# Compact band tables, a reordered load queue and an earlier turn of batch 1 in an eight-core audio tower

## Chip, cores and metric

The kernel runs on all 8 cores of one Trainium2 chip. Each core computes 4 of the 32 batches, with no exchange between cores. The metric is the device time in microseconds (us) of the slowest core. PE is TensorE, DVE is VectorE, ACT is ScalarE, POOL is GpSimd, SP is the engine that issues most DMAs; PEld are PE's weight loads.

## The reference

```python
def reference(x, L0_tok_h0, L0_attn_W, L0_attn_b, L0_ffn_w1, ...):     # x: (32, 256, 256)
    h = _L0_tok_ref(x, L0_tok_h0)          # two low-pass wavelet steps along time: 256 -> 131 -> 69 tokens
    h = h + _L0_attn_ref(_layernorm(h, axis=-1), L0_attn_W, L0_attn_b)     # 16 heads of 16, causal, no output matrix
    h = h + _L0_ffn_ref(_layernorm(h, axis=-1), L0_ffn_w1, ...)
    return h
...
        h = bit_linear(x, w1)              # 8-bit rows times ternary weights; weight scale 1 / mean(abs(w1))
        h = depthwise_conv1d(h.transpose(0, 2, 1), conv_w, conv_b)
        h = jax.nn.silu(h.transpose(0, 2, 1))
        return bit_linear(h, w2)
```

## The kernel before, in words

The program is written by hand, one instruction list for each engine, with semaphores between them; every engine works its list strictly in order. The names j and unit count batches (0 to 3 of a core) and halves of the heads of a batch (unit = 2 j + m).

**Loads.** SP issues, in order: `fb` (band tables, 66 rows of 704 numbers), x of batches 0 to 3, `wqk`, `big` (causal mask and value bias), `wv`, `w1`, `w2` (L202 to L209). ACT issues `small` (identity, head mask, biases; L570).

**Token stage.** PE runs 8 matmuls on a constant (`keep_clock`, L223, 512 columns each) while it waits for `fb`, multiplies the two band tables into one 256 x 69 operator (L390, a contraction over 66 rows), ACT copies that to `TT` (L574), and `tokens(j)` (L229) multiplies it with x of batch j into bank j.

**First norm and projections.** DVE takes the statistics of bank j (`first_stats`, L662 to L666), POOL the power -0.5 (`root`, L922), DVE the shift -mean * rstd (`first_shift`, L680), ACT writes the normalised `xn` (`first_norm`, L478). PE turns it (`turn_xn`, L238), ACT copies the turned tile to `xT` (L483), and `project(pair, n)` (L247) makes the queries (n = 0, 2) and keys (n = 1, 3) of two batches; `keep_qk` (ACT, L490) moves them out of PSUM with their bias.

**Scores.** `fill(unit)` spreads q over a block-diagonal `qblk`: units 0 and 1 on DVE (L691), 2 to 7 on POOL (L950). `scores(unit)` (L273 and L275) adds the mask and q times k into bank 2 or 3. So it needs that bank free, which `add_bias` (DVE, L685, token plus value bias into `yb`) sees to: `add_bias(2)` before `scores(0)`, `add_bias(3)` before `scores(1)`. Then come largest, shift, turn, exponentials, values and the FFN, which the change leaves as they are, but for `absolute` (DVE, L742), the sum of absolute values of half of `w1`.

**Orders around the change** (before). PE: 8 x L223, L390, L223, `tokens` 0, 1, 2, 3, 2 x L223, `turn_xn(0)`, L223, `turn_xn(1)`, L223, `project(0, 0..3)`, `turn_xn(2)`, `turn_xn(3)`, `scores(0)`, `scores(1)`, `project(1, 0..3)`. DVE: two memsets, the copy of the identity into `rows` (L829, L831), stats 0, 1, shift 0, stats 2, shift 1, stats 3, shifts 2 and 3, causal cast (L841), `add_bias(2)`, `fill(0)`, `add_bias(3)`, `fill(1)`, `add_bias(0)`, `add_bias(1)`, `absolute`, `largest(0)`. ACT: table load, TT copy, norms 0 and 1, copies of the turned 0 and 1, norms 2 and 3, `keep_qk(0, 0..3)`.

Of the kernel before, what the change touches and what calls it, by code (L numbers as in the profile page):

```python
# [6 lines left out]
BF16 = mybir.dt.bfloat16  # L7
ALU = mybir.AluOpType
# [31 lines left out]
TAP1, TAP2, PADDED = 2 * L1, HALF1 - 1, 4 * L1  # L40
BANDS = 704
PW = B // 2 * T
BY_DVE = 2
WARM = 8
GROUPS = ((0, 2), (2, 4))
# [8 lines left out]
def build(nc, x, bands, early, late, wqkT, wvT, w1T, w2T, out):  # L54
    with ExitStack() as ctx:
        def sb(name, shape, dt=F32):
            return ctx.enter_context(nc.sbuf_tensor(name, shape, dt))

        def sem(name):
            return ctx.enter_context(nc.semaphore(name))  # L60


        fb = sb("fb", [HALF1, BANDS])
        f1 = fb[:, 0:2 * N].rearrange("p (b n) -> p b n", n=N)
        f2 = fb[:, 2 * N:2 * N + 2 * T].rearrange("p (b t) -> p b t", t=T)
        TT = sb("TT", [P, 2, T])
# [3 lines left out]
        idf = small[:, IDENT:IDENT + P]  # L70
        wqk = sb("wqk", [P, CK, 2 * C])
        wv = sb("wv", [P, CK, C])
# [71 lines left out]
        c_taps, c_early, c_late = sem("c_taps"), sem("c_early"), sem("c_late")  # L144
        c_wqk, c_wv, c_w1, c_w2 = sem("c_wqk"), sem("c_wv"), sem("c_w1"), sem("c_w2")
        x_in = [sem(f"x_in{j}") for j in range(B)]
        out_saved = sem("out_saved")

        c_fill, c_half, c_cast, c_v = sem("c_fill"), sem("c_half"), sem("c_cast"), sem("c_v")
        TT_pe, TT_done = sem("TT_pe"), sem("TT_done")  # L150
# [49 lines left out]
        @block.sync  # L200
        def _(sp):
            sp.dma_start(fb[:], bands).then_inc(c_taps, 16)  # L202
            for j in range(B):
                sp.dma_start(xin[:, j], x[j].rearrange("(p c) d -> p c d", c=2)).then_inc(x_in[j], 16)
            sp.dma_start(wqk[:], wqkT.rearrange("(c p) n -> p c n", p=P)).then_inc(c_wqk, 16)
            sp.dma_start(big[:], late).then_inc(c_late, 16)
            sp.dma_start(wv[:], wvT.rearrange("(c p) n -> p c n", p=P)).then_inc(c_wv, 16)
            sp.dma_start(w1[:], w1T.rearrange("(c p) n -> p c n", p=P)).then_inc(c_w1, 16)
            sp.dma_start(w2[:], w2T.rearrange("(c p) n -> p c n", p=P)).then_inc(c_w2, 16)  # L209
            sp.wait_ge(res_first, 2)  # L210
            save(sp, 0, 2, slice(0, MAIN))
            sp.wait_ge(res_done, 1)
            save(sp, 2, 3, slice(0, MAIN))
            sp.wait_ge(res_done, 2)
            save(sp, 2, 4, slice(MAIN, T))
            sp.wait_ge(out_saved, 16 * SAVES)

        @block.tensor
        def _(pe):
            def keep_clock(n, at):  # L220

                for _ in range(n):
                    pe.matmul(bank[at], idle[:].broadcast_to((P, P)), idle[:].broadcast_to((P, 512)), start=True, stop=True, skip_group_check=True)  # L223

            def tokens(j):

                pe.wait_ge(x_in[j], 16)
                for c in range(2):
                    mm = pe.matmul(bank[j][0:T, 0:C], TT[:, c], xin[:, j, c], start=c == 0, stop=c == 1)  # L229
                mm.then_inc(y_pe, 1)  # L230

            def turn_xn(j):

                pe.wait_ge(xn_done, j + 1)
                if j >= 2:
                    pe.wait_ge((q_kept, k_kept)[j % 2], 1)
                for c in range(CK):
                    mm = pe.transpose(bank[4 + j][:, c * T:(c + 1) * T], xn[:, j, c * P:(c + 1) * P], idf[0:T, 0:T])  # L238
                mm.then_inc(xT_pe, 1)

            def project(pair, n):

                at, tokens = (n % 2) * C + (n // 2) * P, slice(pair * PW, (pair + 1) * PW)
                if pair:
                    pe.wait_ge((q_kept, k_kept)[n % 2], n // 2 + 1)
                for c in range(CK):
                    mm = pe.matmul(bank[(6, 7, 4, 5)[n]][:, 0:PW], wqk[:, c, at:at + P], xT[:, c, tokens], start=c == 0, stop=c == 1)  # L247
                mm.then_inc(qk_pe, 1)
# [409 lines left out]
        def _(dve):  # L658
# [160 lines left out]
            def result(j):  # L819
# [208 lines left out]
```

## Time and profile before

| what | us |
|---|---|
| median of 3 runs (lowest, highest) | 76.58 (76.56, 76.75) |
| the profiled execution, its own time | 76.43 |
| span of its slowest core (core 1) | 74.5 |
| spans of the other seven cores | 72.7 to 73.3 |
| busy on core 1: PE, DVE, ACT, POOL | 65.7, 52.0, 36.9, 25.2 |

The span runs from the first to the last instruction of a core. The profile page and the trace are of the slowest core, unless another is named. A busy PE includes the constant matmuls of `keep_clock`, 16.6 us of its 65.7.

### The profile page before, as it was taken

What the parts mean: (1) busy time and instruction counts of PE and PEld (TensorE: products, weight loads), DVE (VectorE), ACT (ScalarE), POOL (GpSimd) and SP (SyncE); (2) the same over time, 40 slices, a digit from 0 to 9 for tenths busy, and PEclk for the clock granted to TensorE, in tenths of its full rate; (3) what the DMA queues carried; (4) which work ended last, traced back from release to release, by engine and by line L of the source; (5) the groups of instructions that cost most, each with busy time, mean ns of one, the idle gap of its engine ahead of it and who ended that gap; (6) DMA issues with size and microseconds to landing.
All of it is one profiled execution on the core that took longest, in us unless ns stands there. A gap on an engine that the chain in (4) does not pass through costs nothing.

```text
span 74.5 us, 1500 instructions; the slowest of 8 cores (72.7 to 74.5 us)
## 1 busy us (share of the span) xinstructions
PE 65.7 (88%) x546; PEld 49.4 (66%) x546; DVE 52.0 (70%) x150; ACT 36.9 (49%) x83; POOL 25.2 (34%) x40
## 2 busy tenths in 40 slices
PE   4999999899999999999999999959889989578620
PEld 2385564899968889889678667827677665165500
DVE  1040267599900557799997599999987999999740
ACT  3401007960629972453099637997869873204000
POOL 7800036295498000302032035143222125902500
PEclk9999999999999999999999999999999999999999
DMA  1899999982000000000000000000000000000033
GB/s 14 270 134 273 295 303 315 353 315 83 0 0 0 0 0 9 0 0 4 0 0 9 0 4 0 0 0 0 0 9 0 0 0 0 0 0 0 1 75 76
DMA packets 3137, 4.74 MB, mean 64 GB/s; under 512 B 229, under 2 KB 2041, under 8 KB 3131
## 3 DMA queue, kind: packets, MB, share of 16 engines
q1 hardware_dynamic: 2892, 4.49, 21.1%
q10 hardware_dynamic: 239, 0.16, 0.9%
q8 instruction: 4, 0.07, 0.3%
q14 instruction: 2, 0.02, 0.1%
HBM read 4.37 MB, written 0.28 MB: 62 GB/s over the span
## 4 chain that ended last, share of the span: by engine, by line
PE 59%; DVE 29%; issue 4%; ACT 3%; POOL 1%; DVEq 1%
PE pair L275 14%; PE pair L223 7%; PE pair L229 7%; PE pair L247 5%; PE pair L290 5%; PE pair L255 5%; DVE sl L774 4%; PE pair L345 3%; DVE hq L817 3%; PE pair L303 3%; PE pair L273 3%; DVE sl L778 2%; PE pair L390 2%; DVE sl L788 2%; DVE u L810 2%
## 5 line engine op out<-in xcount | busy, mean ns | idle before, releaser
L223 PE MATMUL pair<-idle 128*128 128x512 bf16 x48 | 16.6, 428 | 0.9 <-DVE idle L825 0.9
L345 PE MATMUL pair<-xdT,w 128*128 128x138 f32 x64 | 10.8, 291 | 1.8 <-DVE sl L778 0.9
L275 PE MATMUL pair<-k,qblk 128*128 128x69 f32 x80 | 12.3, 288 | 0.0
L345 PEld LDWEIGHTS pair<-xdT,w 128*128 128x128 f32 x64 | 9.3, 190 | 4.0 <-DVE sl L778 2.3
L275 PEld LDWEIGHTS pair<-k,qblk 128*128 128x128 f32 x80 | 11.6, 192 | 0.0
L950 POOL TENSOR_TENSOR qblk<-q,small 128x552 f32<-128x552 f32 x6 | 7.5, 1274 | 3.2 <-ACT q L490 3.2
L697 DVE TENSOR_REDUCE mx<-pair 128x5 f32<-128x345 f32 x8 | 4.1, 510 | 5.8 <-PE pair L275 5.8
L529 ACT ACTIVATE sl<-pair,small,taps_w 128x138 f32<-128x138 f32 x16 | 7.2, 461 | 1.6 <-PE pair L345 1.6
L273 PE MATMUL pair<-causal,rows 69*128 69x69 bf16 x40 | 7.9, 198 | 0.0
L223 PEld LDWEIGHTS pair<-idle 128*128 128x128 bf16 x48 | 4.9, 107 | 4.3 <-issue 1.6
L958 POOL TENSOR_TENSOR h<-att,yb 69x256 f32<-69x256 f32 x4 | 2.9, 722 | 13.3 <-DVE att L714 13.2
L503 ACT ACTIVATE pT<-pair 69x552 f32<-69x552 f32 x8 | 5.0, 623 | 4.3 <-PE pair L290 4.3
L290 PE MATMUL pair<-small,sc 128*69 128x128 f32 (+1 forms) x40 | 6.3, 270 | 0.2 <-DVE sc L705 0.2
L290 PEld LDWEIGHTS pair<-small,sc 128*69 128x69 f32 (+1 forms) x40 | 4.6, 140 | 2.0 <-issue 1.3
L273 PEld LDWEIGHTS pair<-causal,rows 69*128 69x128 bf16 x40 | 5.6, 141 | 0.4
L774 DVE SCALAR_TENSOR_TENSOR sl<-pair,taps_w,sl 128x136 f32<-128x136 f32 x16 | 5.2, 350 | 0.8 <-ACT tap L538 0.8
L930 POOL TENSOR_TENSOR sl<-sl,tap 128x136 f32<-128x136 f32 x7 | 3.2, 451 | 7.4 <-DVE sl L774 7.4
L373 PE MATMUL pair<-w2q,hq 128*69 128x256 bf16 x32 | 4.4, 276 | 1.0 <-DVE hq L817 0.9
L229 PE MATMUL pair<-xin,TT 128*69 128x256 f32 x16 | 5.1, 487 | 0.0
L662 DVE BATCH_NORM_STATS2 y_st<-pair 69x6 f32<-69x256 f32 x4 | 1.7, 427 | 4.6 <-PE pair L229 4.6
L922 POOL TENSOR_TENSOR h_rs<-h_ve,half 69x1 f32<-69x1 f32 x4 | 2.2, 544 | 7.7 <-DVE h_ve L666 7.7
L922 POOL TENSOR_TENSOR y_rs<-y_ve,half 69x1 f32<-69x1 f32 x4 | 2.2, 547 | 7.6 <-DVE y_ve L666 7.6
(92 smaller groups left out, 124.3 us busy)
## 6 DMA issues: line engine op xcount, KB each, us to landing
xin<-in_x SPq DMA_DIRECT2D x4, 256.0 KB, 6.4
w<-in_w1T SPq DMA_DIRECT2D x1, 1024.0 KB, 11.1
w<-in_w2T SPq DMA_DIRECT2D x1, 1024.0 KB, 12.8
wqk<-in_wqkT SPq DMA_DIRECT2D x1, 512.0 KB, 7.9
wv<-in_wvT SPq DMA_DIRECT2D x1, 256.0 KB, 8.4
fb<-in_bands SPq DMA_DIRECT2D x1, 181.5 KB
big<-in_late SPq DMA_DIRECT2D x1, 162.5 KB, 7.8
out<-res SPq DMA_DIRECT2D x1, 128.0 KB
```

The lines of the kernel that those rows point to most:

```text
L223: pe.matmul(bank[at], idle[:].broadcast_to((P, P)), idle[:].broadcast_to((P, 512)), start=True, stop=True, skip_group_check=True)
L229: mm = pe.matmul(bank[j][0:T, 0:C], TT[:, c], xin[:, j, c], start=c == 0, stop=c == 1)
L273: pe.matmul(bk[:, c * T:(c + 1) * T], rows[:, c * P:(c + 1) * P], causal[:], start=c == 0, stop=False, skip_group_check=True)
L275: mm = pe.matmul(bk[:, c * T:(c + 1) * T], qblk[:, m, j, c * P:(c + 1) * P], k[:, m, tok(j)], start=False, stop=c == QC - 1, skip_group_ch ...
L290: mm = pe.transpose(flat[0:T, c * P:c * P + n], sc[0:n, unit % 2, c], idf[0:n, 0:n])
L345: mm = pe.matmul(bank[FFN_BANKS[n % len(FFN_BANKS)]][:, 0:width(g)], w1[:, c, m * P:(m + 1) * P], xdT[:, c, toks(g)], start=c == 0, stop=c ...
L373: mm = pe.matmul(bank[OUT_BANKS[j]][0:T, 0:C], hq[:, m, tok(j)], w2q[:, m], start=m == 0, stop=m == FK - 1)
L503: act.activation(pT[:, unit % 2], pair[2 + unit % 2][0:T].rearrange("p a n -> p (a n)")[:, 0:FLAT], ACT.Exp).then_inc(p_done, 1)
L529: act.activation(sl[:, SLOTS[g][m], toks(g)], bank[FFN_BANKS[n % len(FFN_BANKS)]][:, 0:width(g)], ACT.Identity, bias=small[:, CB + m:CB + ...
L774: dve.scalar_tensor_tensor(out=c[:, :, 1:T], in0=h[:, :, 0:T - 1], scalar=taps_w[:, 3 * m:3 * m + 1], in1=c[:, :, 1:T], op0=ALU.mult, op1= ...
L922: pool.tensor_tensor(rs[:, j:j + 1], ve[:, j:j + 1], half[:, j:j + 1], ALU.pow).then_inc(done, 1)
L950: pool.tensor_tensor(qblk[:, m, j, 0:FLAT].rearrange("p (h t) -> p h t", t=T), q[:, m, tok(j)].unsqueeze(1).broadcast_to((P, HT, T)), smal ...
```

## The change

The bands are stored without the second shifted copy of the first table (396 numbers per row in place of 704) and in a tile of 128 rows, of which DVE sets rows 64 to 127 to zero first; SP loads rows 0 to 63 and ACT rows 64 and 65, so L390 contracts over 128 rows. `small` moves to SP behind x of batch 1, `wqk` is loaded in two halves. The constant matmuls read a constant that is there from the start and are 7. The copy of the identity into `rows` moves from DVE to ACT. Batch 1 is normalised by DVE alone, without its shift. On PE `tokens(3)` moves behind `turn_xn(1)`; on DVE statistics 2 and 3 move behind batch 1's norm, and `absolute` moves behind `shift(1)`; on ACT norms 2 and 3 mix with `keep_qk`.

```diff
-BANDS = 704
+BANDS = N + 2 + 2 * T
+UNPADDED = 64
-WARM = 8
+WARM = 7
...
-        fb = sb("fb", [HALF1, BANDS])
-        f1 = fb[:, 0:2 * N].rearrange("p (b n) -> p b n", n=N)
+        fb = sb("fb", [P, BANDS])
+        f1 = fb[:, 0:N + 2]
...
-            sp.dma_start(fb[:], bands).then_inc(c_taps, 16)
-            for j in range(B):
+            sp.dma_start(fb[0:UNPADDED], bands[0:UNPADDED]).then_inc(c_taps, 16)
+            for j in range(2):
                 sp.dma_start(xin[:, j], x[j].rearrange("(p c) d -> p c d", c=2)).then_inc(x_in[j], 16)
-            sp.dma_start(wqk[:], wqkT.rearrange("(c p) n -> p c n", p=P)).then_inc(c_wqk, 16)
+            sp.dma_start(small[:], early).then_inc(c_early, 16)
+            for j in range(2, B):
+                sp.dma_start(xin[:, j], x[j].rearrange("(p c) d -> p c d", c=2)).then_inc(x_in[j], 16)
+            for m in range(NT):
+                sp.dma_start(wqk[:, m], wqkT[:, m].rearrange("p (c n) -> p c n", c=CK)).then_inc(c_wqk[m], 16)
...
-                pe.wait_ge(xn_done, j + 1)
+                if j == 1:
+                    pe.wait_ge(xn_dve, 1)
+                else:
+                    pe.wait_ge(xn_done, (1, 0, 2, 3)[j])
...
-            pe.wait_ge(c_fill, 1)
             keep_clock(WARM, 6)
-            pe.wait_ge(c_taps, 16)
+            pe.wait_ge(c_taps, 32)
...
-            for j in range(B):
-                tokens(j)
+            tokens(0)
+            tokens(1)
+            keep_clock(2, 6)
+            tokens(2)
             pe.wait_ge(c_early, 16)
-            keep_clock(2, 6)
             turn_xn(0)
             keep_clock(1, 6)
             turn_xn(1)
-            keep_clock(1, 6)
-            pe.wait_ge(c_wqk, 16)
+            tokens(3)
             pe.wait_ge(xT_done, 2)
...
-            act.dma_start(small[:], early).then_inc(c_early, 16)
-            act.wait_ge(c_fill, 2)
+            act.wait_ge(c_pad, 1)
+            act.dma_start(fb[UNPADDED:HALF1], bands[UNPADDED:HALF1]).then_inc(c_taps, 16)
+            act.wait_ge(c_fill, 1)
...
+            act.copy(rows[:, 0:9 * T].rearrange("p (n t) -> p n t", t=T), idf[0:T, 0:T].unsqueeze(1).broadcast_to((T, 9, T))).then_inc(c_cast, 1)
+            act.copy(rows[:, 9 * T:10 * T], idf[0:T, 0:T]).then_inc(c_cast, 1)
             first_norm(0)
-            first_norm(1)
             keep_xT(0)
             keep_xT(1)
             first_norm(2)
+            keep_qk(0, 0)
+            keep_qk(0, 1)
             first_norm(3)
-            for n in range(4):
-                keep_qk(0, n)
+            keep_qk(0, 2)
+            keep_qk(0, 3)
...
-            dve.memset(idle[:], 1.0).then_inc(c_fill, 1)
+            dve.memset(fb[UNPADDED:P], 0.0).then_inc(c_pad, 1)
             dve.memset(ones[:], 1.0).then_inc(c_fill, 1)
-            dve.wait_ge(c_early, 16)
-            dve.tensor_copy(rows[:, 0:9 * T].rearrange("p (n t) -> p n t", t=T),
-                            idf[0:T, 0:T].unsqueeze(1).broadcast_to((T, 9, T))).then_inc(c_cast, 1)
-            dve.tensor_copy(rows[:, 9 * T:10 * T], idf[0:T, 0:T]).then_inc(c_cast, 1)
             first_stats(0)
             first_stats(1)
             first_shift(0)
+            dve.wait_ge(y_rstd, 2)
+            dve.tensor_scalar(xn[:, 1], bank[1][0:T, 0:C], y_mv[:, 1, 0:1], y_rs[:, 1:2], ALU.subtract, ALU.mult).then_inc(xn_dve, 1)
             first_stats(2)
-            first_shift(1)
             first_stats(3)
             first_shift(2)
             first_shift(3)
             dve.wait_ge(c_late, 16)
-            dve.tensor_copy(causal[:], big[0:T, CAUSAL:CAUSAL + T]).then_inc(c_cast, 1)
-            add_bias(2, 3)
+            dve.tensor_copy(causal[:], big[0:T, CAUSAL:CAUSAL + T]).then_inc(c_causal, 1)
+            add_bias(2, 2)
             fill(0)
-            add_bias(3, 4)
+            add_bias(3, 3)
             fill(1)
-            add_bias(0, 4)
-            add_bias(1, 4)
-            absolute()
+            add_bias(0, 3)
+            add_bias(1, 3)
             largest(0)
             shift(0)
             largest(1)
             shift(1)
+            absolute()
```

## Rows read from the trace of the kernel before

**Rows 1.** Cores: span and mean granted TensorE clock of the slowest.

```profile
core 1: 74.5 us, clock 1.000
```

**Rows 2.** The chain that ended last on core 1: start us, us, what.

```profile
0.94 3.60 PE pair L223 x8
...
6.80 5.02 PE pair L229 x16
...
13.39 2.12 PE pair L247 x16
```

**Rows 3.** Busy time by stretch, core 1: PE, PEld, DVE, ACT, POOL, PEclk, DMA share, GB/s.

```profile
8.00:12.00 4.00, 4.00 (x16) 2.41 (x15) 2.48 (x12) 0.59 (x2) 1.20 (x3) 1.00 1.02 301
...
22.00:40.00 18.00, 17.86 (x221) 15.35 (x220) 12.49 (x34) 10.82 (x19) 4.06 (x6) 1.00 0.01 2
```

**Rows 4.** Timeline, PE's weight loads, core 1: start, us, line op [idle before].

```profile
8.08 0.24 PEld L229 LDWEIGHTS pair<-xin,TT 128*69 128x69 f32 x1 [0.18 <-DMA xin<-in_x]
8.51 0.24 PEld L229 LDWEIGHTS pair<-xin,TT 128*69 128x69 f32 x1 [0.19 <-issue]
...
9.36 2.01 PEld L229 LDWEIGHTS pair<-xin,TT 128*69 128x69 f32 x9 [0.18 <-issue]
```

**Rows 5.** Timeline of core 0: the bands' matmuls, a constant one, batch 1's statistics.

```profile
4.32 1.86 PE L390 MATMUL pair<-fb 66*128 66x138 f32 x8
6.03 0.38 PE L223 MATMUL pair<-idle 128*128 128x512 bf16 x1
...
8.53 0.43 DVE L662 BATCH_NORM_STATS2 y_st<-pair 69x6 f32<-69x256 f32 x1
```

**Rows 6.** Timeline of core 1: DVE's first two instructions.

```profile
0.82 0.06 DVE L825 MEMSET idle<- 128x1 bf16 x1 [0.82 <-PEq L1022]
0.88 0.17 DVE L826 MEMSET ones<- 128x128 f32 x1
```

**Rows 7.** DMA issues: tile, queue, size, median us from issue to landing.

```profile
small<-in_early ACTq DMA_DIRECT2D x1, 86.0 KB, 3.0
```

**Rows 8.** Timeline of core 1: batch 1 from its statistics to its turn.

```profile
10.13 0.43 DVE L662 BATCH_NORM_STATS2 y_st<-pair 69x6 f32<-69x256 f32 x1 [0.55 <-PE pair L229]
...
11.04 0.55 POOL L922 TENSOR_TENSOR y_rs<-y_ve,half 69x1 f32<-69x1 f32 x1 [0.82 <-DVE y_ve L666]
...
11.97 0.56 ACT L478 ACTIVATE xn<-pair,y_sh,y_rs 69x256 f32<-69x256 f32 x1 [0.23 <-DVE y_sh L680]
...
12.59 0.34 PE L238 MATMUL pair<-small,xn 69*128 69x69 f32 x2
```

**Rows 9.** Timeline of core 1: the way to the first two score units.

```profile
11.86 0.43 DVE L662 BATCH_NORM_STATS2 y_st<-pair 69x6 f32<-69x256 f32 x1
...
13.47 0.18 DVE L841 CAST causal<-big 69x69 bf16<-69x69 f32 x1
13.73 0.42 DVE L685 TENSOR_TENSOR yb<-pair,big 69x256 f32<-69x256 f32 x1
14.13 0.38 ACT L490 ACTIVATE q<-pair,small 128x138 f32<-128x138 f32 x1
14.54 0.73 DVE L691 TENSOR_TENSOR qblk<-q,small 128x552 f32<-128x552 f32 x1 [0.39 <-ACT q L490]
...
15.19 0.41 DVE L685 TENSOR_TENSOR yb<-pair,big 69x256 f32<-69x256 f32 x1
...
15.59 0.20 PE L273 MATMUL pair<-causal,rows 69*128 69x69 bf16 x1
...
17.02 0.20 PE L273 MATMUL pair<-causal,rows 69*128 69x69 bf16 x1
```

**Rows 10.** Timeline of core 1: the two engines' fills against each other.

```profile
14.66 1.58 POOL L950 TENSOR_TENSOR qblk<-q,small 128x552 f32<-128x552 f32 x1 [1.35 <-ACT q L490]
15.53 1.31 DVE L691 TENSOR_TENSOR qblk<-q,small 128x552 f32<-128x552 f32 x1
...
19.62 1.11 POOL L950 TENSOR_TENSOR qblk<-q,small 128x552 f32<-128x552 f32 x1 [1.81 <-ACT q L490]
```

More of the change, by code:

```diff
@@ L60, in sem @@
             return ctx.enter_context(nc.semaphore(name))
-        fb = sb("fb", [HALF1, BANDS])
-        f1 = fb[:, 0:2 * N].rearrange("p (b n) -> p b n", n=N)
-        f2 = fb[:, 2 * N:2 * N + 2 * T].rearrange("p (b t) -> p b t", t=T)
+        fb = sb("fb", [P, BANDS])
+        f1 = fb[:, 0:N + 2]
+        f2 = fb[:, N + 2:BANDS].rearrange("p (b t) -> p b t", t=T)
         TT = sb("TT", [P, 2, T])
@@ L70, in build @@
         idf = small[:, IDENT:IDENT + P]
-        wqk = sb("wqk", [P, CK, 2 * C])
+        wqk = sb("wqk", [P, NT, CK, 2 * P])
         wv = sb("wv", [P, CK, C])
@@ L78, in build @@
         ones = sb("ones", [P, P])
-        idle = sb("idle", [P, 1], BF16)
         half = sb("half", [T, B])
@@ L144, in build @@
         c_taps, c_early, c_late = sem("c_taps"), sem("c_early"), sem("c_late")
-        c_wqk, c_wv, c_w1, c_w2 = sem("c_wqk"), sem("c_wv"), sem("c_w1"), sem("c_w2")
+        c_wqk, c_wv, c_w1, c_w2 = [sem(f"c_wqk{m}") for m in range(NT)], sem("c_wv"), sem("c_w1"), sem("c_w2")
         x_in = [sem(f"x_in{j}") for j in range(B)]
         out_saved = sem("out_saved")
-        c_fill, c_half, c_cast, c_v = sem("c_fill"), sem("c_half"), sem("c_cast"), sem("c_v")
+        c_pad, c_fill, c_half, c_cast, c_causal, c_v = sem("c_pad"), sem("c_fill"), sem("c_half"), sem("c_cast"), sem("c_causal"), sem("c_v")
         TT_pe, TT_done = sem("TT_pe"), sem("TT_done")
@@ L154, in build @@
         y_pe, y_shift, y_stat, y_mean = sem("y_pe"), sem("y_shift"), sem("y_stat"), sem("y_mean")
-        y_var, y_rstd, xn_done, y_bias = sem("y_var"), sem("y_rstd"), sem("xn_done"), sem("y_bias")
+        y_var, y_rstd, xn_done, xn_dve, y_bias = sem("y_var"), sem("y_rstd"), sem("xn_done"), sem("xn_dve"), sem("y_bias")
         xT_pe, xT_done, qk_pe, q_kept, k_kept = sem("xT_pe"), sem("xT_done"), sem("qk_pe"), sem("q_kept"), sem("k_kept")
@@ L222, in keep_clock @@
                 for _ in range(n):
-                    pe.matmul(bank[at], idle[:].broadcast_to((P, P)), idle[:].broadcast_to((P, 512)), start=True, stop=True, skip_group_check=True)
+                    pe.matmul(bank[at], nc.const_aps.tensor(1.0, (P, P), BF16), nc.const_aps.tensor(1.0, (P, 512), BF16), start=True,
+                              stop=True, skip_group_check=True)
             def tokens(j):
@@ L241, in project @@
             def project(pair, n):
-                at, tokens = (n % 2) * C + (n // 2) * P, slice(pair * PW, (pair + 1) * PW)
+                at, tokens = n % 2 * P, slice(pair * PW, (pair + 1) * PW)
+                if pair == 0 and n % 2 == 0:
+                    pe.wait_ge(c_wqk[n // 2], 16)
                 if pair:
@@ L246, in project @@
                 for c in range(CK):
-                    mm = pe.matmul(bank[(6, 7, 4, 5)[n]][:, 0:PW], wqk[:, c, at:at + P], xT[:, c, tokens], start=c == 0, stop=c == 1)
+                    mm = pe.matmul(bank[(6, 7, 4, 5)[n]][:, 0:PW], wqk[:, n // 2, c, at:at + P], xT[:, c, tokens], start=c == 0, stop=c == 1)
                 mm.then_inc(qk_pe, 1)
@@ L382, in sum_weights @@
                 pe.matmul(bank[1][:, 0:4], ones[:], wsum[:].rearrange("p i h -> p (i h)"), start=True, stop=True).then_inc(w_sum, 1)
-            pe.wait_ge(c_fill, 1)
             keep_clock(WARM, 6)
-            pe.wait_ge(c_taps, 16)
+            pe.wait_ge(c_taps, 32)
             for c in range(2):
                 for b in range(2):
-                    mm = pe.matmul(bank[7][:, c * 2 * T:(c + 1) * 2 * T], f1[:, b, c:N:2], f2[:, b].unsqueeze(1).broadcast_to((HALF1, 2, T)),
+                    mm = pe.matmul(bank[7][:, c * 2 * T:(c + 1) * 2 * T], f1[:, 2 * b + c:2 * b + c + N - 1:2], f2[:, b].unsqueeze(1).broadcast_to((P, 2, T)),
                                    start=b == 0, stop=b == 1)
@@ L408, in _ @@
             turn_xn(3)
-            pe.wait_ge(c_cast, 3)
+            pe.wait_ge(c_cast, 2)
+            pe.wait_ge(c_causal, 1)
             scores(0)
@@ L475, in first_norm @@
             def first_norm(j):
-                act.wait_ge(y_shift, j + 1)
+                act.wait_ge(y_shift, j + 1 if j == 0 else j)
                 act.activation(xn[:, j], bank[j][0:T, 0:C], ACT.Identity, bias=y_sh[:, j:j + 1], scale=y_rs[:, j:j + 1]).then_inc(xn_done, 1)
@@ L1006 @@
     bands = np.zeros((HALF1, BANDS), np.float32)
-    bands[:, :2 * N] = taps[0, TAP1 + TAPS - 2 - 2 * L1 + 4 * at + 2 * rows + np.arange(N)].reshape(HALF1, 2 * N)
-    bands[:, 2 * N:2 * N + 2 * T] = taps[1 + rows, TAP2 - (HALF1 - 1) + at + np.arange(T)].reshape(HALF1, 2 * T)
+    bands[:, :N + 2] = taps[0, TAP1 + TAPS - 2 - 2 * L1 + 4 * at[:, 0] + np.arange(N + 2)]
+    bands[:, N + 2:] = taps[1 + rows, TAP2 - (HALF1 - 1) + at + np.arange(T)].reshape(HALF1, 2 * T)
     bqk = b[:2 * C].reshape(2, NT, P).transpose(2, 1, 0).reshape(P, 4)
@@ L1015 @@
         "late": np.concatenate([causal, np.broadcast_to(b[2 * C:], (P, C))], 1),
-        "wqkT": wT[:, :2 * C], "wvT": wT[:, 2 * C:],
+        "wqkT": wT[:, :2 * C].reshape(CK, P, 2, NT, P).transpose(1, 3, 0, 2, 4).reshape(P, NT, CK * 2 * P), "wvT": wT[:, 2 * C:],
         "w1T": np.asarray(L0_ffn_w1).T, "w2T": np.asarray(L0_ffn_w2).T,
```

## The prediction

> **What bounds the kernel now.** I read the cores first: the time is that of core 1, 74.5 us at a mean granted clock of 1.000 [rows 1], while the other seven end at 72.7 to 73.3. Next the chain that ended last on core 1: up to 39 us it is PE almost alone, first the constant matmuls, then the tokens (L229, 5.02 us), a short passage through ACT, and the projections (L247) [rows 2]. The busy times by stretch agree: between 22 and 40 us PE is busy for 17.86 of 18.00 us [rows 3]. So what moves the start of PE's solid stretch, `project(0)` at 13.39 now, moves the end by as much, unless PE stalls behind it.
>
> Why core 1 is late is seen in its weight loads. Those of the token matmuls start 0.43 us apart (8.08, 8.51); from 9.36 on nine take 2.01 us, 0.22 each [rows 4]. Each feeds the same matmul, so this is the lower level of the clock, 1.2 GHz, and then the higher, 2.4. On core 0 the constant matmul at 6.03 takes 0.38 us [rows 5], less than the 0.45 that each of the eight at the start has (3.60 / 8), so core 0 is at 2.4 by then. Yet PE of core 1 had run without a gap since 0.94 [rows 2]. In the early work of both, what isn't a matmul over all 128 rows is L390, over 66. When the clock rises differs from core to core, and the latest of eight sets the time.
>
> I measure from S, the start of batch 1's statistics on DVE: 10.13 on core 1 [rows 8], 8.53 on core 0 [rows 5]. On core 1 `scores(0)` begins at 15.59 = S + 5.46 and `scores(1)` at 17.02 = S + 6.89, right behind it [rows 9].
>
> **S in the new kernel.** One constant matmul less is 0.43 us; without the wait for a memset (which itself starts at 0.82 [rows 6]) PE can start at about 0.8 in place of 0.94 [rows 2]. L390 moves from 4.32 to 3.75, if the bands are there. They come in two pieces now. The two rows that ACT loads wait for DVE's memset of 396 columns: 128 columns take 0.17 us [rows 6], so about 0.5, and they are issued at 1.35. `small`, 128 rows, lands 3.0 us behind its issue [rows 7]; as upper end that gives 4.35, the lower is no delay, 3.75. Two rows are far less than 128, so I take 3.8. Behind L390 core 0 needs 8.53 - 4.32 = 4.21 us to S [rows 5]: S = 8.0, for a core whose clock rises as core 0's did. The latest of eight lies between that and core 1's course moved up by 0.6 us, 9.5. With 128 rows in L390 nothing early sets it apart from matmuls under which cores did rise, so I stay near the lower end and let two token matmuls run at half pace (0.43 us): S = 8.4.
>
> The other limit is x of batch 1, for which core 1 waited until 8.08 [rows 4]. Ahead of it go 66 x 396 numbers in place of 66 x 704, 79 KB less, and `small`, 86 KB [rows 7], goes behind: 165 KB, at 301 GB/s [rows 3] some 0.55 us. So it lands at 7.5 at the latest, `tokens(1)` takes 4 x 0.22 us and its reader starts 0.25 later: S = 8.65 at most. The forecast keeps 7.9 to 8.7.
>
> **From S to the scores.** Batch 1's power ends at S + 1.46 [rows 8]. One DVE norm then replaces DVE's shift and ACT's 0.56 us [rows 8]: I price it as `add_bias`, the same shape and also out of PSUM, 0.42 [rows 9], between nothing and 0.56. `turn_xn(1)` goes at S + 2.0, behind `turn_xn(0)` and a constant matmul; it was S + 2.46 [rows 8]. But `tokens(3)` now stands behind it, 4 x 0.22 = 0.88 [rows 4]. `project(0)` starts at S + 3.05, before at S + 3.26 [rows 2]: of the 0.46, 0.2 stays.
>
> What is late next is statistics 3. They began at S + 1.73; now they wait for `tokens(3)`, S + 3.2. Queued behind them on DVE are shifts 2 and 3, the causal cast, `add_bias(2)` and `fill(0)`, and `scores(0)` on PE waits for the last. From statistics 3 to the cast it was 1.61 us [rows 9]: S + 4.8. `add_bias(2)` follows within the 0.26 of before, which held a wait for a norm that is now done earlier; I take half. `fill(0)` can follow 0.34 later, as 15.53 followed 15.19 [rows 9, 10]: S + 5.3.
>
> ACT's part hangs on shift 2, which is behind statistics 3 too, at S + 3.95: norm 2 from S + 4.2, the first q copy 0.46 behind it, ending at S + 5.02. POOL's first fill started 0.15 behind the end of that copy (14.51 to 14.66 [rows 9, 10]): S + 5.17. Before, DVE was first by 0.12 us (14.54). Now POOL is first, by 0.12.
>
> That matters because the two fills exclude each other. POOL's takes 1.11 alone, but 1.58 when DVE holds, ending 0.97 behind DVE's 15.27; DVE's takes 0.73 first and 1.31 second, ending 0.6 behind POOL's 16.24 [rows 9, 10]. So: POOL to S + 6.28, `fill(0)` to S + 6.87, `scores(0)` at S + 6.92. POOL's next fill holds until S + 7.84, 0.97 later; `fill(1)` ends at S + 8.43, and `scores(1)` starts at S + 8.48 (PE is free for it 1.43 behind the start of `scores(0)`). It was S + 6.89: 1.59 us are given back.
>
> No row shows POOL ahead on free ports with DVE 0.1 us behind. The Trainium skill, "SBUF - State Buffer", section Who interferes with whom, states that a VectorE instruction with two inputs in SBUF and a GpSimd one that reads SBUF exclude each other, and that whichever is issued first keeps the shared ports to its end. By that order the sum is the one above, 76.3; were DVE let in first all the same, it would be the first rival's 75.4.
>
> **Edits costed at nothing,** with their covers. The copy into `rows` on ACT: ACT idles from the TT copy to norm 0. `small` behind x 1: its first readers come behind S + 1, and it puts 86 KB ahead of x 2 and 3 where the bands take 79 away. SP's two more issues (`small`, half of `wqk`): the transfers queue behind one another anyway, and PE wants `wqk` at S + 3 only. ACT's table load, later by its DMA issue: done well ahead of the TT copy. `absolute` goes from ahead of `largest(0)` to behind `shift(1)`, while PE still does projections. Without its cover each costs its own duration.
>
> **The sum.** `scores(1)` on the latest core: 8.4 + 8.48 = 16.88, before 17.02, so -0.14. Behind it nothing changes and PE is solid. The profiled execution took 76.43: 76.3. The median of the runs shown is 76.58, 0.15 above it. A measurement of this kernel can tell about 0.3%, 0.23 us, from no change, so faster is below 76.35 and slower above 76.81. With S from 7.9 to 8.7 the forecast spans 75.8 to 76.6.
>
> **Rivals.**
> 1. DVE's `fill(0)` goes first. For it: the margin is 0.12 us between sums of a dozen durations. Against it: both paths start at the same statistics 3, so an error shifts them together. Then `fill(0)` ends at S + 6.03, `scores(0)` starts at S + 6.15 (behind `turn_xn(3)`), POOL ends at S + 7.0, `fill(1)` at S + 7.6, `scores(1)` starts at S + 7.63, that is 16.03: 0.99 less, 75.4.
> 2. The latest core's clock stays late (slower). Its place is PE's run from the first matmul to `tokens(1)`, its price up to 1.1 us (S = 9.5), so 17.98 for `scores(1)`: 0.96 more, 77.4. It decides from S = 8.9 on. For it: zeros in the added rows may do nothing for the clock, the two rows by ACT may leave PE idle at 3.8, and one bad core of eight is enough. Against it: seven cores were quicker even with 66 rows. The Trainium skill, "TensorE: Matmul & The Clock Gate", Part 1, has the clock follow how busy the engine is; by that rule the padding changes nothing and this rival holds, 77.4. Core 1, without a gap and still low at 8.51 [rows 2, 4], speaks against it.
> 3. x of batch 1 comes no earlier than now, 8.08: S = 9.2, 0.8 above the forecast, 77.1. For it: core 1 waited for it [rows 4]. Against it: 165 KB less ahead.
>
> **How the numbers follow.** Forecast 0.47; rival 1 0.27; rival 2 0.18; rival 3 0.08. Of the forecast's 0.47, by its span, 0.26 is faster, 0.18 the same, 0.03 slower; rival 1 is faster throughout, rivals 2 and 3 slower but for 0.02 that is the same. Faster 0.53, same 0.20, slower 0.27. Both signs hold much, so the forecast's own 75.8 to 76.6 stands beside the range. That takes in rival 1 with 0.2 for S, and rivals 2 and 3 up to their full price: 75.2 to 77.4.
>
> **What would show it.** Right: on the slowest core batch 1's statistics at 8.2 to 8.7; L390 over 128 rows at 3.75 to 3.9; token loads 0.22 apart before `tokens(1)` ends; POOL's first fill at 1.1 us and DVE's first stretched to 1.5; PE idle for over 1.5 us ahead of `scores(0)` at S + 6.9. Wrong: DVE's first fill at 0.73 (rival 1); token loads 0.43 apart at 9 us on some core (rival 2); batch 1's statistics released by its x behind 8 us (rival 3); or a new stall between `scores(1)` and 40 us.

## The result, and the profile after

The changed kernel takes 78.78 us (78.74 to 78.90), the kernel before, beside it on the same chip, 76.57 (76.45 to 76.75): a ratio of 1.0284, interval 1.025 to 1.0319. It is slower by 2.2 us, outside the range of 75.2 to 77.4. The profiled execution took 78.79 us, against 76.43 before. Medians are over all executions; ratios, here and below, are to the kernel before on the same chip and leave out executions over 1.5% above the fastest or with one die's cores over 1% behind the other's at a lower clock.

First the cores again, to be read against [rows 1]: span and mean granted TensorE clock.

```profile
core 3: 76.7 us, clock 0.955
core 4: 73.3 us, clock 1.000
...
core 6: 76.9 us, clock 0.956
```

Six cores end at 72.7 to 73.3 us, ahead of the 74.5 of before. Two end late, and only these two have a mean clock of 0.955 or 0.956; the others are at 0.993 or higher. The page of core 6, the slowest, shows where the clock was low: the span in 40 slices, one digit for each tenth.

```profile
PE   5999989799999999999999999996969998579630
...
PEclk9999999985558999999999999999999999999999
```

Stretch by stretch on core 6 (PE, PEld, DVE, ACT, POOL busy, PEclk, DMA share, GB/s):

```profile
13.00:14.00 1.00, 0.78 (x6) 0.46 (x5) 0.89 (x4) 1.00 (x4) 0.49 (x2) 1.00 0.99 299
14.00:15.00 1.00, 0.80 (x8) 0.69 (x9) 1.00 (x3) 1.00 (x5) 1.00 (x1) 1.00 1.00 365
15.00:16.00 1.00, 1.00 (x12) 0.98 (x11) 1.00 (x2) 0.01 (x1) 1.00 (x2) 1.00 1.05 368
16.00:17.00 1.00, 1.00 (x11) 0.93 (x10) 1.00 (x3) 0.00 (x0) 0.93 (x1) 0.88 0.90 304
...
18.00:20.00 2.00, 2.00 (x10) 2.00 (x10) 1.53 (x3) 0.38 (x1) 0.09 (x1) 0.50 0.03 10
...
22.00:24.00 2.00, 2.00 (x7) 1.22 (x6) 0.00 (x0) 0.38 (x1) 2.00 (x3) 0.60 0.00 0
22.00:40.00 18.00, 18.00 (x195) 14.88 (x193) 10.47 (x27) 8.79 (x17) 4.80 (x5) 0.96 0.00 1
```

From 16.77 to 23.60 the granted clock is 0.50, that is 1.2 GHz, while PE is busy for all of it; on core 3 from 16.29 to 23.12, also 6.83 us. I call this a fall. In the 2.2 us before it PE is busy without a gap; ahead of that lies thin work, 0.78 and 0.80 of the slices from 13 and 14 us. Between 11 us and `scores(0)` PE idles for 0.42 us, on core 6 as on the cores that kept their clock. The chain of core 6 tells what the thin stretch is made of, and then what the low clock costs (start us, us, what).

```profile
8.29 0.44 DVE y_st L676
...
10.72 0.88 PE pair L234 x4
11.62 0.44 DVE y_st L676
...
13.69 0.46 ACT xn L488
14.15 0.04 issue
14.20 0.34 PE pair L246 x2
14.54 0.19 PE pair L283
...
16.12 0.17 PE pair L283
...
18.40 3.78 PE pair L257 x16
22.18 2.49 PE pair L265 x8
```

`tokens(3)` (10.72) releases statistics 3 (11.62), these in the end norm 3 on ACT, that `turn_xn(3)`, and `scores(0)` goes at 14.54. PE's longest wait in these steps is the one for norm 3:

```profile
14.20 0.34 PE L246 MATMUL pair<-small,xn 69*128 69x69 f32 x2 [0.31 <-ACT xn L488]
```

Then sixteen projections (L257) take 3.78 us; sixteen took 2.12 before [rows 2].

The front (tables, loads and PE's work up to the tokens) did what it was to do. On core 6 L399 starts at 3.73 over 128 rows (3.66 on core 5, 3.73 on all others). The clock of core 6 rises at 6.53, the start of the first granted-clock record in its trace (ahead of that record the row PEclk shows 9 all the same), and the eight token weight loads from 6.14 on take 1.67 us together, where at 8.08 on core 1 before two lay 0.43 apart [rows 4]. PE's timeline, then that of its weight loads:

```profile
3.73 2.05 PE L399 MATMUL pair<-fb 128*128 128x138 f32 x8
```

```profile
6.14 1.67 PEld L234 LDWEIGHTS pair<-xin,TT 128*69 128x69 f32 x8 [0.65 <-ACT TT L585]
```

S, the start of batch 1's statistics, is 8.29 on core 6, against 10.13 [rows 8]; `scores(0)` starts at S + 6.25 and `scores(1)` at 16.10 = S + 7.81, against S + 5.46 and S + 6.89 [rows 9]. So the slowest core was 0.92 us ahead at `scores(1)`.

**A rule that the runs bear out** turns this into a sum. A core that keeps its clock ends 57.5 us behind the start of `scores(1)`: 74.5 - 17.02 before, 73.3 - 15.89 on core 4 after, and 57.4 to 57.5 on every such core of the eleven experiments. The two cores that fell need 60.8, 3.3 more. From before to after: 1.84 gained up to S, 0.92 lost from S to `scores(1)`, 3.3 lost to the clock; +2.4, as the spans say (74.5 to 76.9).

### The profile page after: what moved, and what is told of

It reads as the page before. It is cut to its first block, busy times and chain, and to the rows that moved or that the text cites. A ratio compares the mean times of both kernels' runs of the same rounds, so it can differ in the third digit from the quotient of the medians.

```text
span 76.9 us, 1494 instructions; the slowest of 8 cores (72.7 to 76.9 us)
## 1 busy us (share of the span) xinstructions
PE 67.4 (88%) x541; PEld 51.6 (67%) x544; DVE 51.7 (67%) x148; ACT 37.0 (48%) x84; POOL 26.0 (34%) x40
## 4 chain that ended last, share of the span: by engine, by line
PE 55%; DVE 30%; ACT 5%; issue 4%; POOL 1%; DVEq 1%
PE pair L285 14%; PE pair L265 5%; PE pair L227 5%; PE pair L300 5%; PE pair L257 5%; DVE sl L788 4%; PE pair L234 4%; PE pair L355 3%; PE pair L283 3%; DVE hq L831 3%; PE pair L313 3%; DVE sl L792 2%; PE pair L399 2%; ACT xn L488 2%; DVE sl L802 2%
## 5 line engine op out<-in xcount | busy, mean ns | idle before, releaser
L227 PE MATMUL pair<-const-bfloat16-1.0 128*128 128x512 bf16 x43 | 15.0, 426 | 0.8 <-PEq L1033 0.8
L285 PE MATMUL pair<-k,qblk 128*128 128x69 f32 x80 | 13.2, 299 | 0.0
L285 PEld LDWEIGHTS pair<-k,qblk 128*128 128x128 f32 x80 | 12.2, 202 | 0.0
L227 PEld LDWEIGHTS pair<-const-bfloat16-1.0 128*128 128x128 bf16 x46 | 4.7, 106 | 3.9 <-issue 2.1
L257 PE MATMUL pair<-xT,wqk 128*128 128x138 f32 x32 | 6.0, 362 | 0.0
L257 PEld LDWEIGHTS pair<-xT,wqk 128*128 128x128 f32 x32 | 5.8, 263 | 0.1
L933 POOL TENSOR_TENSOR h_rs<-h_ve,half 69x1 f32<-69x1 f32 x4 | 2.7, 675 | 7.7 <-DVE h_ve L680 7.7
```

The source lines that it names most:

```text
L227: pe.matmul(bank[at], nc.const_aps.tensor(1.0, (P, P), BF16), nc.const_aps.tensor(1.0, (P, 512), BF16), start=True, stop=True, skip_group_ ...
L257: mm = pe.matmul(bank[(6, 7, 4, 5)[n]][:, 0:PW], wqk[:, n // 2, c, at:at + P], xT[:, c, tokens], start=c == 0, stop=c == 1)
L285: mm = pe.matmul(bk[:, c * T:(c + 1) * T], qblk[:, m, j, c * P:(c + 1) * P], k[:, m, tok(j)], start=False, stop=c == QC - 1, skip_group_ch ...
```

## The experiments

**Is it the thin stretch?** Theory: PE's thin stretch ahead of `scores(0)` lets the clock fall. Rival: the new front does. The first kernel changes the full change in one place: it fills the stretch with two matmuls whose result nothing reads.

```diff
             turn_xn(2)
+            pe.wait_ge(k_kept, 1)
+            keep_clock(2, 7)
             turn_xn(3)
```

> The changed kernel with two constant matmuls of 512 columns between turn_xn(2) and turn_xn(3), into a bank that is free there, so that TensorE works where core 3 was idle from 13.55 to 14.02 us; nothing else is touched. Theory (TensorE's thin stretch between the first projections and scores(0) lets the granted clock fall): no core falls to 1.2 GHz between 16 and 24 us, all spans lie at 72.5 to 73.6 us, and the time is about 75.3 us. Rival (the fall comes from the front of the kernel, the earlier start with its compact tables): two cores or so still fall for some 6.8 us, with spans of 76.7 and more, and the time stays at 78.6 to 78.9 us.

It took 75.53 us (75.35 to 75.61), ratio 0.9831 [0.9799, 0.9863] to the kernel before: 3.2 us less than the changed kernel's 78.78, and no core fell in any of its four executions (the lowest mean clock is 0.990). Core 5, PE's timeline and two stretches in the columns of above:

```profile
13.55 0.32 PE L246 MATMUL pair<-small,xn 69*128 69x69 f32 x2
13.72 0.61 PE L227 MATMUL pair<-const-bfloat16-1.0 128*128 128x512 bf16 x2
14.17 0.34 PE L246 MATMUL pair<-small,xn 69*128 69x69 f32 x2
```

```profile
13.00:14.00 1.00, 0.90 (x8) 0.55 (x6) 0.92 (x4) 1.00 (x4) 0.50 (x2) 1.00 1.02 341
...
18.00:20.00 2.00, 2.00 (x17) 1.85 (x16) 1.85 (x3) 1.50 (x4) 1.33 (x2) 1.00 0.01 2
```

`scores(1)` is still at S + 7.81 there, so the two matmuls moved nothing but the clock. In the changed kernel the two cores that fell are those whose clock had risen last (6.05 and 6.53 us). Here cores 0 and 5 rose at 6.52 and 6.48 and kept it. (Core 3 of the changed kernel was idle from 13.71, not from 13.55 as the expectation has it.)

The second kernel closes the stretch by undoing one move of the full change:

```diff
             tokens(2)
+            tokens(3)
             pe.wait_ge(c_early, 16)
             turn_xn(0)
             keep_clock(1, 6)
             turn_xn(1)
-            tokens(3)
```

> The changed kernel with tokens(3) moved back directly behind tokens(2), ahead of the turns of batches 0 and 1, as the kernel before has it. Theory (the thin stretch): statistics 3 and the chain behind them come about 0.7 us earlier, the turns of batches 2 and 3 follow the projections with less idle time, no core falls, and the time is 75.0 to 75.4 us. Rival (the front of the kernel): a fall stays on some core and the time is 78.5 us or more. If the clock holds but the later start of the projections costs more than the earlier statistics give, 75.6 to 76.2 us.

74.98 us (74.93 to 75.16), ratio 0.9772 [0.9744, 0.9799]. No core fell. The chain of its slowest core, 5:

```profile
11.84 2.15 PE pair L257 x16
13.98 0.32 PE pair L246 x4
14.43 0.25 PE pair L285 x2
...
17.38 1.93 PE pair L257 x16
```

The turns of batches 2 and 3 follow the projections without a wait (PE's wait, 0.36 us, now lies ahead of the projections), and the sixteen projections at 17.38 take 1.93 us, not 3.78. `scores(1)` starts at S + 7.15 there: the moved `tokens(3)` had cost 0.66 of the 0.92, beside the clock.

**The front alone, and what the padding does.** The third kernel is the one before with the padded tables in their two pieces and the seven starting matmuls; the other loads keep their old order.

```diff
-            sp.dma_start(fb[:], bands).then_inc(c_taps, 16)
+            sp.dma_start(fb[0:UNPADDED], bands[0:UNPADDED]).then_inc(c_taps, 16)
...
-            pe.wait_ge(c_fill, 1)
             keep_clock(WARM, 6)
...
             act.dma_start(small[:], early).then_inc(c_early, 16)
+            act.wait_ge(c_pad, 1)
+            act.dma_start(fb[UNPADDED:HALF1], bands[UNPADDED:HALF1]).then_inc(c_taps, 16)
```

> The kernel before with the front of the change alone: compact tables padded to 128 rows and loaded in two pieces, seven starting matmuls on a built-in constant, no wait ahead of them. The loads of x and the constants, all norms, turns and statistics are as before. Theory (the thin stretch of the moved middle lets the clock fall): no fall here, the clock is high by about 6.5 us on every core, and the time is 75.0 to 75.6 us, near what was forecast for the whole change less its gain in the middle. Rival (the front causes the fall): one or more cores fall between 15 and 25 us and the time is above 78 us. If rows padded to 128 do nothing for the clock, one core is late as core 1 was before and the time is 76.2 to 76.8 us.

75.67 us, between 74.89 and 76.54; no core fell, so this front alone does not bring the fall. The new middle (from the statistics to `scores(1)`) on the old front was not run. The highest execution, the profiled one (76.54), is high by a late rise of the clock, at 9.72 on core 2. Its PE:

```profile
4.44 2.21 PE L390 MATMUL pair<-fb 128*128 128x138 f32 x8 [0.51 <-DMA fb<-in_bands]
```

PE idles until 4.44 because the bands arrive late. It isn't ACT's two rows that are late: in the trace of core 2 their packets end at 2.70, those of SP's 64 rows at 3.98. L390 is late on three more cores (4.10 to 4.72), whose clocks rose at 3.72 to 6.43, so a late start alone does not make a late rise. Here ACT issues `small` ahead of its two rows; that these bytes delay SP's rows is argued, not shown, and with the new order of loads the bands were still late on a core now and then (4.86 on core 2 of the kernel with `fill(0)` held back, below).

The fourth kernel is that of the first experiment with 66 rows in place of 128, loaded in one piece:

```diff
-        fb = sb("fb", [P, BANDS])
+        fb = sb("fb", [HALF1, BANDS])
...
-            sp.dma_start(fb[0:UNPADDED], bands[0:UNPADDED]).then_inc(c_taps, 16)
+            sp.dma_start(fb[:], bands).then_inc(c_taps, 16)
```

> The first of these kernels (thin stretch filled) with the compact tables contracted over 66 rows, in one transfer, as before, instead of the padded 128. If the padding is what brings the high clock early on every core: on some core it comes only at 8 to 10 us, and the time is 76 to 77.5 us. If the padding does nothing: the same time as the first kernel within 0.2 us, every core high by 6.6 us, and what moved the clock forward is the earlier start of TensorE's work.

77.02 us (76.98 to 77.06 in ten executions), 1.5 above its twin. On six of eight cores the clock rose only at 9.1 to 10.1 us. Core 0 in both kernels, PE's matmuls and weight loads, first with 66 rows:

```profile
0.79 3.15 PE L227 MATMUL pair<-const-bfloat16-1.0 128*128 128x512 bf16 x7 [0.79 <-PEq L1032]
3.73 2.05 PE L399 MATMUL pair<-fb 66*128 66x138 f32 x8
...
6.14 3.68 PE L234 MATMUL pair<-xin,TT 128*69 128x256 f32 x8
```

then with 128:

```profile
0.79 3.14 PE L227 MATMUL pair<-const-bfloat16-1.0 128*128 128x512 bf16 x7 [0.79 <-PEq L1035]
3.73 2.04 PE L399 MATMUL pair<-fb 128*128 128x138 f32 x8
...
6.13 2.24 PE L234 MATMUL pair<-xin,TT 128*69 128x256 f32 x8
```

Up to 6.13 PE's instructions agree to 0.01 us, one by one; of what PE does only the rows differ. The one rises at 10.10, the other at 6.52. Zero rows that compute nothing bring the clock 3.6 us earlier, which settles what the prediction left open in its rival 2.

**Making the stretch thinner.** If thin work is the cause, the good second kernel must break when its `scores(0)` is held up. So `fill(0)` goes behind `add_bias(3)`, which also puts GpSimd's fill well ahead of VectorE's.

```diff
             add_bias(2, 2)
-            fill(0)
             add_bias(3, 3)
+            fill(0)
             fill(1)
```

> The run with tokens(3) put back, and on VectorE fill(0) behind add_bias(3), so that GpSimd's fill is issued about 0.5 us or more ahead of VectorE's, not 0.1. Theory A (the one issued first holds): GpSimd's fill takes 1.1 to 1.2 us, VectorE's fill(0) takes 1.2 us or more by its record. Theory B (VectorE is let in whenever it comes): VectorE's fill(0) takes 0.72 us and GpSimd's 1.7 us or more. In both scores(0) starts 0.4 to 1.0 us later than S + 5.6, so TensorE has a thinner stretch ahead of it; if that decides the clock, a fall to 1.2 GHz behind 15 us shows on some core and the time is 78 us or more; if not, the time is 75.3 to 76.2 us.

79.11 us (79.08 to 79.13 in three executions, 77.28 in the fourth): in the profiled one four cores fell (spans 77.0 to 77.2), four didn't (73.7 to 73.9). Core 1, which fell, and then core 0, which did not, PE's wait and two stretches:

```profile
14.88 0.19 PE L283 MATMUL pair<-causal,rows 69*128 69x69 bf16 x1 [0.88 <-DVE qblk L705]
```

```profile
14.00:15.00 1.00, 0.12 (x3) 0.15 (x3) 1.00 (x3) 0.47 (x3) 1.00 (x2) 1.00 0.94 309
...
18.00:20.00 2.00, 2.00 (x11) 2.00 (x11) 1.09 (x3) 0.11 (x1) 0.00 (x0) 0.50 0.00 0
```

```profile
14.00:15.00 1.00, 0.34 (x5) 0.37 (x5) 1.00 (x2) 0.25 (x2) 1.00 (x1) 1.00 0.93 320
...
18.00:20.00 2.00, 2.00 (x17) 1.86 (x17) 1.97 (x3) 1.35 (x4) 1.18 (x2) 1.00 0.08 27
```

Both cores idled for 0.88 us ahead of `scores(0)`. The four that fell had risen at 6.29 to 6.75, the four others at 5.36 or earlier. So the thin stretch brings the fall, and where it comes after the core's own rise takes part. Some core is always hit: in every execution of this kernel and of the changed one at least one core has a mean clock of 0.977 or lower.

The fills answered to neither theory whole. On core 0 GpSimd's two (from 12.82) and VectorE's two (from 13.76):

```profile
12.82 2.67 POOL L961 TENSOR_TENSOR qblk<-q,small 128x552 f32<-128x552 f32 x2 [0.52 <-ACT q L500]
```

```profile
13.76 2.32 DVE L705 TENSOR_TENSOR qblk<-q,small 128x552 f32<-128x552 f32 x2
```

GpSimd's first took 1.11 us, undisturbed, but it had only 0.17 us left (to 13.93) when VectorE's `fill(0)` started, which took 0.76; so this pair says little. GpSimd's second, from 13.89, took 1.60, ending 0.97 behind `fill(0)`; VectorE's second, from 14.44, took 1.63, ending 0.58 behind GpSimd's. These read as one that is in and holds, and a next one that waits. But in the changed kernel GpSimd's fill, issued 0.10 ahead, did not hold.

**The middle as before.** With the clock safe, is the new middle worth anything? The next kernel keeps the front of the full change and takes the old middle.

```diff
-            tokens(0)
-            tokens(1)
-            keep_clock(2, 6)
-            tokens(2)
+            for j in range(B):
+                tokens(j)
...
-            dve.tensor_scalar(xn[:, 1], bank[1][0:T, 0:C], y_mv[:, 1, 0:1], y_rs[:, 1:2], ALU.subtract, ALU.mult).then_inc(xn_dve, 1)
             first_stats(2)
+            first_shift(1)
             first_stats(3)
```

> The changed kernel with its front (compact padded tables, two pieces, order of loads, seven starting matmuls, copy of rows on ScalarE) and with the middle as the kernel before has it: tokens(0) to tokens(3) in a row, batch 1 normalised by ScalarE with a shift, ScalarE's four norms ahead of the q and k copies. In all runs so far a core that keeps its clock ends 57.5 us behind the start of scores(1), and with the old middle scores(1) starts 6.89 us behind batch 1's statistics (S), with the new one 7.80, with tokens(3) put back 7.15. Theory (the new middle is a loss of its own beside the clock): S + 6.89 on every core, no fall, S at 8.2 to 8.7, time 74.6 to 75.0 us, 0.1 to 0.4 below the run with tokens(3) put back. Rival (the new middle earns something once the clock holds): 75.1 us or more.

75.56 us (75.32 to 76.09): the theory fell. Its slowest core, 7, PE:

```profile
10.61 1.08 PE L234 MATMUL pair<-xin,TT 128*69 128x256 f32 x4 [1.31 <-DMA xin<-in_x]
```

With everything earlier, x of batch 3 is what comes last on this core: `tokens(3)` waits for its transfer until 10.61, statistics 3 start at 11.73, and `scores(1)` follows them by 5.0 us, close to the 5.2 of before (17.02 - 11.86 [rows 9]). I blamed `small`, which goes ahead of x 2 and 3, and moved it to the other queue:

```diff
-            sp.dma_start(small[:], early).then_inc(c_early, 16)
...
             act.dma_start(fb[UNPADDED:HALF1], bands[UNPADDED:HALF1]).then_inc(c_taps, 16)
+            act.dma_start(small[:], early).then_inc(c_early, 16)
```

> The kernel with the new front and the old middle, with small loaded by ScalarE's queue behind its two rows of the tables, not by SyncE's between x of batch 1 and x of batch 2. In that kernel statistics 2 and 3 were released by their token matmuls 0.25 to 1.4 us late on most cores, and scores(1) came 5.0 us behind statistics 3 on each. Theory (small ahead of x 2 and 3 makes the old middle wait for x; the new middle hides it, as its tokens(3) is late anyway): statistics 3 at S + 1.7 to 1.8, scores(1) at S + 6.9, 74.5 to 74.9 us. Rival (the same bytes on another queue delay x as much): statistics 3 still up to S + 3, 75.3 us or more.

75.54 us (75.17 to 75.69): the time is the same, and this theory fell too. Now x of batch 1 was late on the slowest core, 6:

```profile
8.24 1.95 PE L233 MATMUL pair<-xin,TT 128*69 128x256 f32 x8 [1.31 <-DMA xin<-in_x]
```

This is as the rival had it, that the same bytes delay x from either queue; S is 9.36 on that core, against 8.14 on core 7 with `small` on SP's queue. With `tokens(3)` put back the new middle is 0.6 us faster than the old one on the same front. That it wins back what it loses behind S by wanting x 2 and 3 later fits these waits, but no run isolates it.

**The sum of the first matrix.** `absolute` goes back ahead of `largest(0)`, in the kernel with `tokens(3)` put back.

```diff
+            absolute()
             largest(0)
             shift(0)
             largest(1)
             shift(1)
-            absolute()
```

> The run with tokens(3) put back, and VectorE's absolute() ahead of largest(0) again as in the kernel before. Theory (TensorE is the bound behind scores(1), so that the place of the sum costs and gives nothing): largest(0) 1.1 to 1.2 us later, scores(1) to the end 57.4 to 57.5 us as before, the same time, 74.9 to 75.2 us. Rival (VectorE is on the path there, and the move of the sum pays its length): about 76 us.

74.83 us (74.77 to 74.86), ratio 0.9758 [0.974, 0.9777], not told apart from the 0.9772 of its parent. On core 1 `largest(0)` starts behind it at 17.03, S + 8.72 in place of S + 7.59:

```profile
15.91 1.20 DVE L756 TENSOR_REDUCE wsum<-w 128x1 f32<-128x1024 f32 x1
17.03 0.50 DVE L711 TENSOR_REDUCE mx<-pair 128x5 f32<-128x345 f32 x1
```

The end stays 57.4 to 57.5 behind `scores(1)`. Moving the sum costs and gives nothing.

**The fills kept apart,** on that kernel:

```diff
+                if unit == BY_DVE:
+                    pool.wait_ge(q_dve, BY_DVE)
                 pool.wait_ge(q_kept, 2 * (j // 2) + m + 1)
```

> The run with tokens(3) put back and the sum ahead of largest(0), and GpSimd's first fill waits until both fills of VectorE are done. Theory (the shared access is what stretches fill(1) to 1.3 us and GpSimd's to 1.78): fill(1) takes 0.72 us, GpSimd's fills 1.1 us, scores(1) starts 1.43 us behind scores(0) in place of 1.56, and the time falls by 0.1 to 0.15 us to 74.6 to 74.75. Rival (GpSimd's fills are needed by then): scores(2) waits for q_pool, 75.0 us or more.

Core 1, VectorE's `fill(1)` and GpSimd's two:

```profile
13.52 0.72 DVE L705 TENSOR_TENSOR qblk<-q,small 128x552 f32<-128x552 f32 x1
```

```profile
14.38 2.17 POOL L963 TENSOR_TENSOR qblk<-q,small 128x552 f32<-128x552 f32 x2 [2.43 <-DVE qblk L705]
```

The local effect came as expected, `scores(1)` 1.42 us behind `scores(0)` and at S + 7.01. The time didn't follow: 74.96 us (74.78 to 75.39), ratio 0.9766 [0.9741, 0.9792], not told apart from the 0.9758 above. The end stays 57.4 to 57.5 us behind `scores(1)`, so GpSimd's later fills cost nothing. S of the slowest core, 8.3 to 8.6 in the profiled executions of these three kernels, varies by more than the 0.14 gained.

**A hole by itself.** Two kernels put an idle stretch in the old middle, which has no moved `tokens(3)`: a memset on VectorE ahead of `fill(0)`.

```diff
             add_bias(2, 3)
+            dve.memset(hole[:], 0.0)
             fill(0)
```

> The kernel with the new front and the old middle, and on VectorE a memset of 1100 columns (about 1.1 us, into a tile that nothing reads) ahead of fill(0), so that scores(0) starts about 1.1 us later and TensorE is idle for it. Theory (an idle stretch of TensorE ahead of scores(0) can cost more than its own length, through the clock): some cores fall to 1.2 GHz for about 6.8 us, their ends lie 57.5 + 3.3 us behind scores(1), the time is 78.5 to 79.5 us. Rival (a hole costs its own length): no fall, 75.7 to 76.2 us.

75.73 us (75.52 to 75.79), no fall: the rival held. The memset took 0.97 us, but VectorE would have waited for part of it, so `scores(0)` moved by 0.55 only on the slowest core (3.46 to 4.01 us behind statistics 3). The length of the idle time by itself is thus not what decides: between 11 us and `scores(0)` PE idled for 0.50 to 0.54 us here, more than the 0.42 of the changed kernel, and core 7, whose clock rose at 6.32, kept it. What differs between the two I can't say. So the same with 2000 columns:

> The kernel with the new front and the old middle, and ahead of fill(0) a memset of 2000 columns, where 1100 moved scores(0) from 3.46 to 4.01 us behind statistics 3 and no core fell. 900 more columns are some 0.8 us. Theory (the thin stretch decides the clock): with scores(0) at 4.8 us behind statistics 3 one or more cores fall to 1.2 GHz for 6.83 us behind 15 us, and the time is 78.5 to 80 us. Rival (it does not): 76.4 to 76.8 us, the longer hole's own length above 75.7.

79.76 us (79.24 to 79.91), ratio 1.0345 [1.0313, 1.0378]. `scores(0)` lies 5.0 us behind statistics 3, about 0.95 more than with the short hole, and the time rose by 4.0. Core 3, the slowest (77.4 us):

```profile
14.00:15.00 1.00, 0.00 (x0) 0.00 (x0) 1.00 (x3) 0.35 (x3) 1.00 (x1) 1.00 0.89 260
...
18.00:20.00 2.00, 2.00 (x11) 2.00 (x11) 0.66 (x2) 0.00 (x0) 0.00 (x0) 0.50 0.00 1
```

It ends 60.8 us behind `scores(1)`, as core 6 of the changed kernel did. Core 0, whose clock had risen at 4.51, fell for 3.4 us; the other six, among them core 7 with its rise at 6.52, paid the hole's length alone. In every one of the five executions some core's mean clock is 0.956.

## Why the prediction was wrong

The step that failed is the last of the sum: "Behind it nothing changes and PE is solid." PE was solid, at half its clock. Up to `scores(1)` the latest core was ahead of the sum, at 16.10 in place of 16.88; behind it the core took 60.8 us, not the 57.5 that "nothing changes" stands for. The prediction had the fact in hand: it listed an idle PE of over 1.5 us ahead of `scores(0)` among its signs and gave it no price but its length. PE idled there for 0.42 us from 11 us on, and the clock fell all the same. The Trainium skill, "TensorE: Matmul & The Clock Gate", Part 1, has the clock follow how busy the engine is; I weighed that rule on the padding alone. For the stretch between the projections and `scores(0)` the filled stretch, the moves and the longer hole agree with it (no fall with the stretch filled, 6.83 us at 1.2 GHz with it open); the short hole, idle for longer without a fall, shows that idle time alone does not give the answer.

Point by point:

- **S.** Forecast 8.4 on the latest core, measured 8.29. L399 starts at 3.73 (3.8). Rival 2, a late clock, did not come about; with 66 rows it did on six of eight cores (fourth kernel), so the padding is what excluded it. There the rule of the Trainium skill just named, as I read it for the prediction (the padding changes nothing), and the runs differ, and the runs decide.
- **The moves behind S.** Statistics 3 start at S + 3.33 (3.2), the first fills at S + 5.29 on POOL and S + 5.38 on DVE (5.17 and 5.3). The norm on DVE took 0.54 us, priced at 0.42 within 0 to 0.56.
- **The order of the fills.** Forecast: POOL, first by 0.12, holds. POOL was first by 0.10, and DVE's fill took 0.72, POOL's two 3.34 us together:

```profile
13.67 0.72 DVE L705 TENSOR_TENSOR qblk<-q,small 128x552 f32<-128x552 f32 x1
...
14.65 1.31 DVE L705 TENSOR_TENSOR qblk<-q,small 128x552 f32<-128x552 f32 x1
```

```profile
13.58 3.34 POOL L961 TENSOR_TENSOR qblk<-q,small 128x552 f32<-128x552 f32 x2 [0.51 <-ACT q L500]
```

  That is rival 1's order, so the path of the forecast from S to `scores(1)`, S + 8.48, was wrong too, on the long side. Its `scores(1)` was S + 7.63, measured S + 7.81, and its time, 75.4, is what the kernel takes once the clock is held (75.53). The rule of the Trainium skill, "SBUF - State Buffer", Who interferes with whom, that the one issued first keeps the ports, fits the second fills of the kernel with `fill(0)` held back, where GpSimd's started 0.55 us ahead of VectorE's, and not this lead of 0.1: the start in the trace may not be the moment at which the ports are taken. That last reading is argued, not shown.
- **x of batch 1** (rival 3) did not bound the changed kernel; on the slowest cores of the two kernels with the old middle x of batch 3 and x of batch 1 came last.
- **`absolute`** at nothing: shown, with `tokens(3)` put back.
- **None of the rivals** took the clock behind 16 us as its mechanism. The slower side of the range was rival 2's 77.4, a late rise; a fall costs three times as much.

## What to carry to other kernels

Price an idle or thin stretch of TensorE twice, by its length and by what the matmuls behind it cost at the lower clock: here waits of PE ahead of `scores(0)` that add up to 0.42 us (the changed kernel) and to 1.2 to 1.4 us (the two kernels made thinner) took 3.3 us more on the cores that fell for 6.83 us, and in all 13 executions of these three kernels at least one of the eight cores was hit. How much a core bears isn't a matter of idle time alone: 0.5 us of it passed in the kernel with the short hole. Two matmuls into a free bank, or one step moved back, gave it back: the kernel with `tokens(3)` put back runs at 0.977 of the time before, where the full change ran at 1.028. Look at the mean clock of each core before any chain, and keep early matmuls on all 128 rows, if need be with zeros.

## What the runs showed of the hardware

- Padding with zeros raises the clock earlier: 6.52 against 10.10 us on core 0 with instruction times on PE that agree to 0.01 us up to 6.13. Without it six of eight cores rose at 9.1 to 10.1.
- The clock can fall under work that keeps PE busy throughout: on core 6 it fell at 16.77, 2.2 us after `scores(0)` had begun, and stayed at 1.2 GHz for 6.83 us. All seven falls of that length (two here, four with `fill(0)` held back, one with the longer hole) end 60.7 to 60.8 us behind `scores(1)`, where 57.4 to 57.5 is the rule.
- Cores whose clock rose earlier can pass the same stretch unharmed (5.36 us or earlier, against 6.05 or later for those that fell, in the changed kernel and in the one with `fill(0)` held back). An early rise is no safeguard in general: with the longer hole a core that rose at 4.51 fell, for 3.4 us, and one that rose at 6.52 did not.
- A lead of 0.10 us does not give GpSimd the shared access: its fill took 1.78 to 1.79 us on every core of the changed kernel, VectorE's 0.72.
